# Three two-part products instead of one fp32 product for the first layer of the edge network

**Trace summary.** The page is one execution under the profiler, slowest core; times in us unless marked ns, Lnnn a source line. Parts: engine busy times, 40 slices in busy tenths (PEclk is TensorE's granted clock), DMA queues, the critical chain, the costliest instruction groups (busy, mean ns, idle before and its releaser), DMA issues. The chain is left out here.

```text
span 4757.8 us, 114420 instructions
## 1 busy us (share of the span) xinstructions
PE 4521.8 (95%) x33989; PEld 4268.0 (90%) x33989; DVE 4102.5 (86%) x5823; ACT 3557.1 (75%) x6878; POOL 3317.0 (70%) x3396
## 2 busy tenths in 40 slices
PE   7999999999999999999999999999999999998256
PEld 6999999999999999999999999999999999998144
DVE  4999999999999999999999999999999999996435
ACT  3777777777777777777777777777777777777136
POOL 3777777777777777777777777777777777773370
PEclk9999999999999999999999999999999999999578
DMA  8999999999999999999999999999999999996220
GB/s 212 220 228 230 229 225 227 228 225 227 227 225 229 224 224 229 225 228 228 227 225 227 225 227 227 224 229 225 225 229 226 227 228 226 226 227 160 93 75 28
DMA packets 522148, 1010.61 MB, mean 212 GB/s; under 512 B 120832, under 2 KB 379072, under 8 KB 471800
## 3 DMA queue, kind: packets, MB, share of 16 engines
q1 hardware_dynamic: 403544, 758.08, 68.5%
q0 software_dynamic: 112960, 242.16, 22.0%
q10 hardware_dynamic: 5600, 9.83, 0.7%
HBM read 830.78 MB, written 186.16 MB: 214 GB/s over the span
## 5 line engine op out<-in xcount | busy, mean ns | idle before, releaser
L858 PE MATMUL psum<-chi,zhi 128*128 128x256 f32 x7840 | 2196.2, 287 | 0.0
L861 PE MATMUL psum<-clo,zhi 128*128 128x256 f32 x7840 | 2121.9, 279 | 0.0
L548 POOL DMA_INDIRECT gx<-in_xg,idxs x1568 | 1558.3, 994 | 653.9 <-issue 466.2
L553 POOL DMA_INDIRECT gq<-qtab,idxs x1568 | 1488.3, 949 | 477.8 <-issue 474.2
L860 PE MATMUL psum<-chi,zlo 128*128 128x256 f32 x6272 | 1752.8, 279 | 0.0
L858 PEld LDWEIGHTS psum<-chi,zhi 128*128 128x128 f32 x7840 | 1471.7, 188 | 1.9 <-issue 1.9
L861 PEld LDWEIGHTS psum<-clo,zhi 128*128 128x128 f32 x7840 | 1470.6, 188 | 0.0
L712 DVE TENSOR_TENSOR z<-psum,shb 128x1536 f32<-128x1536 f32 (+1 forms) x784 | 1132.8, 1486 | 301.8 <-PE psum L830 301.8
L860 PEld LDWEIGHTS psum<-chi,zlo 128*128 128x128 f32 x6272 | 1177.7, 188 | 1.6 <-issue 1.6
L601 ACT ACTIVATE zhi<-z 128x1536 fp32r<-128x1536 f32 (+1 forms) x784 | 992.3, 1266 | 3.8 <-DVE z L712 3.2
L739 DVE TENSOR_TENSOR zlo<-z,zhi 128x512 fp32r<-128x512 f32 x1568 | 993.4, 698 | 0.0
(11 more groups left out here) (212 smaller groups left out, 5671.5 us busy)
## 6 DMA issues: line engine op xcount, KB each, us to landing
shb<-shc SPq DMA_DIRECT2D x392, 640.0 KB
shb<-shc SPq DMA_DIRECT2D x392, 512.0 KB
rows<-ot SPq DMA_DIRECT2D x392, 416.0 KB
e<-in_eT SPq DMA_DIRECT2D x392, 128.0 KB
drow<-rankd SPq DMA_DIRECT2D x392, 128.0 KB
gx<-in_xg,idxs POOLq DMA_INDIRECT x1568
gq<-qtab,idxs POOLq DMA_INDIRECT x1568
qtab<-qs ACTq DMA_DIRECT2D x25, 256.0 KB, 6.0
```

The costliest lines, as they stand in the source:

```text
L548: nc.gpsimd.indirect_dma_start(out=gx[:, s, k, :], out_offset=None, in_=xg[:, :], in_offset=bass.IndirectOffsetOnAxis(ap=ids[:, k:k + 1], ...
L553: nc.gpsimd.indirect_dma_start(out=gq[:, s, k, :], out_offset=None, in_=qtab[:, :], in_offset=bass.IndirectOffsetOnAxis(ap=ids[:, TC + k:T ...
L858: mm(tpb[:, k, :], zhi[:, s, j, e], chi[:, j, :], start=(j == 0), stop=False)
L861: last = mm(tpb[:, k, :], zhi[:, s, j, e], clo[:, j, :], start=False, stop=(j == ST - 1))
```

**Timings so far.**

| | before |
|---|---|
| median of 3 runs (lowest to highest) | 4765.5 us (4761.28 to 4767.49) |
| profiled execution: its time / its span | 4759.57 us / 4757.8 us |
| TensorE products busy (share of the span), count | 4521.8 us (95%), 33,989 |
| VectorE busy | 4102.5 us (86%) |
| ScalarE busy | 3557.1 us (75%) |
| GpSimd busy | 3317.0 us (70%) |
| mean granted TensorE clock | 0.975 of full speed |
| first layer, line 840 | 784 records, 402.5 us busy |

**Reference program.**

```python
def tensor_product(x_e, sh, w, C):
    acc = sh[:, 0:1] * (x_e @ C[:, 0, :])
    for s in range(1, S):
        acc = acc + sh[:, s:s + 1] * (x_e @ C[:, s, :])
    return acc * w

def mlp2(x, w1, b1, w2, b2):
    return jax.nn.relu(x @ w1 + b1) @ w2 + b2

wk = mlp2(edge_features, k_w1, k_b1, k_w2, k_b2)
wv = mlp2(edge_features, v_w1, v_b1, v_w2, v_b2)
k = tensor_product(x_dst, edge_sh, wk, Cqk).reshape(-1, H, DQK)
v = tensor_product(x_dst, edge_sh, wv, Cv).reshape(-1, H, DV)
attn = jnp.einsum('ehd,ehd->eh', q[edge_src], k)
```

**Patch.** The first layer's weights are split once at the start into `w1hi` and `w1lo`. Once per pair of chunks ScalarE copies the features into `e2hi` and VectorE puts the rest into `e2lo`, each about a step ahead of their use; for each chunk TensorE makes three `float32r` products of 512 columns in place of the fp32 product. The turning of the features still reads `e2`.

```diff
+        w1hi = eb("w1hi", [P, 2, P], f32r)
+        w1lo = eb("w1lo", [P, 2, P], f32r)
...
+                    v.tensor_copy(w1hi[:, :, :], w1[:, :, :]).then_inc(w_split, 1)
-                    dve.wait_ge(w_split, 4)
+                    dve.wait_ge(w_split, 5)
+                    v.tensor_tensor(w1lo[:, :, :], w1[:, :, :], w1hi[:, :, :].bitcast(fp32), ALU.subtract)
...
+            e2hi = ms("e2hi", [P, CH], f32r)
+            e2lo = ms("e2lo", [P, CH], f32r)
...
 # ScalarE
+                    def pair_first_part(c):
+                        act.wait_ge(e_in[c.r // 2 % 2], 32 * (c.turn(4) + 1))
+                        if c.old(1):
+                            act.wait_ge(h_full, c.value())
+                        act.sem_inc(act_passed, 1)
+                        f(e2hi[:, :], e2[:, c.r // 2 % 2, :], ACT.Copy).then_inc(ehi_done, 1)
...
                             z_first_part(c, 1)
+                        if c.r % 2 == 1 and (c + 1).there() and c.there():
+                            pair_first_part(c + 1)
                         if t.there() and c.there():
                             act.wait_ge(wkq_done, t.value() + 1)
                             lay_bias()
...
                     lay_bias()
+                    pair_first_part(Chunk(0, 0))
                     steps(act, step, block=P)
...
 # VectorE
+                    def pair_rest(c):
+                        dve.wait_ge(ehi_done, c.turn(2) + 1)
+                        v.tensor_tensor(e2lo[:, :], e2[:, c.r // 2 % 2, :], e2hi[:, :].bitcast(fp32),
+                                        ALU.subtract).then_inc(elo_done, 1)
...
                             z_rest(c)
+                            if c.r % 2 == 1 and (c + 1).there():
+                                pair_rest(c + 1)
...
+                    pair_rest(Chunk(0, 0))
                     steps(dve, step)
...
 # TensorE, hidden(c)
-                        mm(hbank, w1[:, c.r % 2, :], e2[:, s, :], start=True, stop=True).then_inc(h_full, 1)
+                        pe.wait_ge(elo_done, c.turn(2) + 1)
+                        mm(hbank, w1hi[:, c.r % 2, :], e2hi[:, :], start=True, stop=False)
+                        mm(hbank, w1lo[:, c.r % 2, :], e2hi[:, :], start=False, stop=False)
+                        mm(hbank, w1hi[:, c.r % 2, :], e2lo[:, :], start=False, stop=True).then_inc(h_full, 1)
```

More of the change, by code:

```diff
@@ L427, in gnn_kernel @@
             w_opened, bias_laid = sem("w_opened"), sem("bias_laid")
+            ehi_done, elo_done = sem("ehi_done"), sem("elo_done")
             kq_done, vv_done, attn_done = sem("kq_done"), sem("vv_done"), sem("attn_done")
```

**Predicted.** TensorE, busy all the time in the main loop, was taken as the limit: 4765.5 us, less 75 for the shorter first layer, plus 5 for collisions and the longer start, about 4696 us, with a range of 4675 to 4740.

**Outcome.** Run time went down by 1.4%.

| | before | after |
|---|---|---|
| median of 3 runs (lowest to highest) | 4765.5 us (4761.28 to 4767.49) | 4698.56 us (4694.74 to 4703.04) |
| span of the profiled execution | 4757.8 us | 4692.9 us |
| TensorE products busy, count | 4521.8 us, 33,989 | 4457.5 us, 34,381 |
| VectorE busy | 4102.5 us (86%) | 4220.1 us (90%) |
| ScalarE busy | 3557.1 us (75%) | 3672.0 us (78%) |

The ratio of the times is 0.9862, with a 95% interval from 0.9842 to 0.9881: the kernel became 1.4% faster, by 66.9 us, clear of the scatter of the runs.

The account below looks back on a forecast made before the run.

Parts of the forecast that it names:

- TensorE is the limit, and what it saves shortens every chunk: Main loop: TensorE is always busy, so its saving shortens all 392 chunks by 0.15 to 0.21 us, 60 to 84 in all.
- The fp32 product is four passes at 0.215 us: First layer before the change: one fp32 product takes 0.86 us on TensorE, four passes of 512 columns at 0.215 us.
- A `float32r` product of 512 columns takes between 0.215 and 0.236 us: First layer after: each two-part product costs between an fp32 pass and twice 0.118 us, three together 0.65 to 0.71 us.
- No price for changing from fp32 to two-part products: TensorE around the first layer: two fp32 sums and the first two-part product fit in 0.79 us, so no switching price.
- The splitting fits beside TensorE; 5 us for collisions and a longer start: Per pair, ScalarE's copy (0.62 us) and VectorE's subtraction (0.69 us) fit, VectorE at some 96%; 5 us added for collisions, start.
- The way to slower: Features, needed about 6 us earlier, land late and ScalarE waits: over 0.5 us per pair, about 4800 us; slower 0.08.

**Why the prediction was right, and which term was off.**

- *TensorE is the limit, and what it saves shortens every chunk.* So it was. With the splitting kept and the fp32 product put back the kernel took 4760.98 us, beside 4761.52 for the kernel before; with the three products kept and the features split only once it took 4697.13 us, beside 4698.56 for the changed kernel. The main cause of the result is that three single-pass products replace a product of four passes on an engine that is busy all the time in the main loop: from the sums ahead of the first layer to those behind it a chunk took 1.975 us of TensorE before and 1.812 us after (means over 360 chunks), and 392 x 0.163 = 64 us is nearly all of the 67 us between the medians of three runs each; beside 13 later runs of the kernel before (median 4761.52) the gain is 63 us.
- *The fp32 product is four passes at 0.215 us.* That reading of the 0.86 us, from the product's start to the next start, carried the sum. The Trainium skill, in "FP8 and Floating Point Precision", section "TensorE Precision Notes", says that a true fp32 product goes through the array in four passes, high and low part of each operand by each other. The trace agrees in the time: 0.86 us for 512 columns is four times the 0.216 us of a bf16 product of 512 columns in the same place. The changed kernel makes no low-by-low product.
- *A `float32r` product of 512 columns takes between 0.215 and 0.236 us.* It took 0.233 (1.81 us, less 0.67 for two sums and 0.44 for four turned tiles, divided by three; 0.23 straight from start to start), inside the bounds but near the upper one. This is the term that was mis-sized: the prediction took 75 us out of its bounds of 60 to 84 without a reason for that point, and 64 to 67 came. The better value was in the trace before the change: `float32r` products of 256 columns stood 0.118 us apart, and twice that, the upper bound, would have given 60 us. The price goes with the columns, since 0.233 is nearly twice 0.118. That `float32r` sets it was shown by making the parts bf16: 0.216 us. The Trainium skill, in "TensorE: Matmul & The Clock Gate", section "Back-to-back issue gap", gives for an isolated product at the full clock columns divided by 2.4 GHz plus 2.5 ns, about 216 ns for 512 columns, and for a row of weight loads and products 131 ns. The bf16 products and the fp32 passes here agree with the first figure (0.216 and 0.215 us); the `float32r` products do not, no product here comes near the second, and the measurement decides.
- *No price for changing from fp32 to two-part products.* None was seen: from the start of the four turned tiles to the second `float32r` product 0.68 us pass, 0.44 for the tiles and 0.24 for the first product, against 0.23 between the next starts.
- *The splitting fits beside TensorE; 5 us for collisions and a longer start.* The copy took 0.61 us and the subtraction 0.69, VectorE rose to 95.6% of the main loop, where some 96% had been forecast, and its waits for TensorE before its first product of a chunk fell from 301.8 to 152.3 us. The 5 us were not spent: with the splitting alone the time did not move (ratio 1.0, 0.999 to 1.0009). This and the products' price were errors of 5 and some 8 to 11 us in opposite directions, so it is partly luck that 4696 us lies so near to 4698.56.
- *The way to slower: the features land late and ScalarE waits for them.* The copy of the features never waited in 196 times, though it comes 5.9 us ahead of the products that use it (2005.82 against 2011.75 us in the trace) and the DMA engines' share reads 98%. The features' load is issued more than a step ahead of the copy: 16.7 us in the median, never under 11.

**What to carry to other kernels.**

Where one engine's instructions follow each other without a gap, the sum over start-to-start distances on that engine is the forecast, and work added to others was free here as it went into their waits: the subtraction's 0.69 us per pair of chunks took 135 us of VectorE's time in all, and its waits went from 302 to 152 us. Take the price of an instruction from start to start of the same operand type, over a stretch whose ends are the same in both kernels, and let it grow with the columns unless two sizes in the trace show a fixed part. An fp32 product of 512 columns is worth splitting only if three `float32r` products (0.70 us) or bf16 ones (0.65 us) against 0.86 us pay for the work of splitting, which another engine must have room for. What rounding the parts to bf16 does to the accuracy was not measured. To find the next limit, look at an engine's pauses and not only at its busy share: with a still shorter first layer GpSimd, busy 76%, had none left but the 0.30 us between its gathers.

**What the runs showed of the hardware.**

- One `float32r` product costs about 0.455 us per 1000 columns in a row of products (0.233 us for 512, 0.118 for 256), at a granted clock of 1.00; one pass of an fp32 product and one bf16 product cost 0.42 (0.215 and 0.216 us for 512). What in `float32r` makes the 8% was not tried.
- The `float32r` rate is not quite fixed. The 56 tensor products of a chunk took 6.62 us from first to last start in nearly all chunks of the kernels before and after, but 6.38 us in every fourth chunk in the traces of the two kernels with a still shorter first layer (two products, or bf16). These are also the two traces in which GpSimd has no slack left; that the one makes the other is not shown, and what sets the rate is open.
- A gather of node rows on GpSimd took 0.95 to 1.00 us in the mean, and at least 0.30 us passed before the next one. Between a chunk's last gather and its use on TensorE lay 21 us before and after the change, 6 us with two of the three products and 9 us with bf16 parts.
- With two of the three products the time fell into two groups 32 to 41 us apart. No trace of the slower group was taken, so the cause is open.
